# Eight-stage attention and FFN kernel: weight products and transfers around the first FFN reordered, rounding passes merged, casts moved, last group narrowed

## Chip, cores and metric

One Trainium2 chip, 8 cores, one launch. Each core works on 128 of the 256 rows of one of four batches and never waits for another core. The metric is the device time of the slowest core in microseconds (us), lower is better.

## What is computed

The input `x` has 4 x 256 rows of 256 features, the context 4 x 256 x 64. Eight residual stages follow one another, each on a layernorm of `x`:

```python
x = x + L0_xattn(layernorm(x), ctx)   # similarity to the context, softmax over 256
x = x + L0_ffn(layernorm(x))          # 16 experts x 176, top 4, and a shared expert of 704
x = x + L1_xattn(layernorm(x), ctx)   # 16 heads, latent attention with rope
x = x + L1_ffn(layernorm(x))          # ternary weights, activations rounded to 8 bits, hidden 1024
x = x + L2_xattn(ctx, layernorm(x))   # top-k similarity mask added to an adjacency
x = x + L2_ffn(layernorm(x))          # 8 small experts, top 2
x = x + L3_xattn(layernorm(x), ctx)   # 16 heads, latent attention
x = x + L3_ffn(layernorm(x))          # as L0_ffn, with normalized scores
```

In the rounded FFN `xq = clip(round(x / s), -128, 127)` with `s = max|x| / 127 + 1e-5`, and the same for the hidden activations. Both large FFNs multiply the 256 features with 2816 + 704 = 3520 gate columns and as many up columns, and the gated hidden with 3520 down rows.

## The kernel before, in words

Five engine programs and one DMA queue (`block.sync`, SP) are written by hand; each runs its own list in order, and semaphores link them. All transfers leave from the one SP list: what stands behind a waiting entry waits too.

**The large FFNs** (`ffn(f, stage)` on every engine, f = 0 and 1) take the hidden columns in `NG` = 7 groups of `GW` = 512; 7 x 512 = 3584, so the last group carries 64 columns of zeros. A group's gate and up matrices (1 MB) go into one of four slots of `ringGU`, its down matrix (0.5 MB) into `ringD`. Most groups are "split": ScalarE (ACT) casts gate and up to a rounded high part (`high`, line 1161), VectorE (DVE, line 912) and GpSimd (POOL, lines 1375, 1377 and 1368) compute the low parts into `WGr`, which has two buffers, and TensorE (PE) takes 12 matmuls of 512 columns (line 549). Group 0 of f = 0 and group 2 of f = 1 are "whole" (line 527, 8 matmul halves in the trace). Then come an activation (ACT), the product with the scores (`hidden`, DVE line 926), four transposes (line 559), a copy back (ACT line 1236) and the down product (line 567). In PE's list turn g holds gate and up of group g, a product step where there is one, the transposes of g-1 and the down product of g-2.

**Weight products.** `FUSE_STEPS[0]` are eight steps that multiply weights of L1_xattn with each other (per group of heads: part 0 is line 445, part 1 line 456); they depend on `rawB` alone. PE runs a step in `fuse`, ACT copies the result out in its own `fuse` (lines 1139 and 1144). They fill PE where it would otherwise wait. Steps 0 and 1 stand behind the first attention (`FUSE_FIRST`), steps 2 to 5 in turns 2 to 5 of the first FFN, step 6 after the transposes of L1_xattn's start and step 7 after its first query product (line 605): this start is called the fill here. `FUSE_BANKS` names the PSUM banks of each step, and a step waits until the last step in its bank is copied. `FUSE_STEPS[1]` are 20 steps of the same kind for L3_xattn, spread over the stages between.

**L1_ffn** (`quantized`): DVE centres `x`, takes the largest magnitude (line 1037), forms the scale, rounds by adding and subtracting 1.5 x 2^23 in two passes over the data (lines 1045 and 1048), PE transposes the bf16 result (line 733), and the same for the hidden (lines 1071, 1074, 750).

**L3_xattn** (`attention(1, 6)`): eight pairs of heads in a software pipeline. For pair t, DVE takes the maximum (line 985), scales it (line 990), ACT exponentiates (line 1280), DVE normalizes (lines 997, 998), PE transposes (line 660). In between ACT casts the first two groups of the last FFN (`high(1, 0, ...)`, `high(1, 1, ...)`, the latter at the turns in `SPLIT_AT`), and POOL computes their low parts as soon as a cast is there. `keep_clock` issues products that nothing reads.

## Time and profile before

| | us |
|---|---|
| three runs: lowest, median, highest | 225.36, 225.49, 225.50 |
| the profiled execution | 225.06 |
| its span, first to last instruction, slowest core | 223.5 |
| spans of the eight cores | 221.7 to 223.5 |
| busy in the span: PE, DVE, ACT, POOL | 196.9, 138.4, 116.6, 54.9 |
| DMA bytes read per core | 41.5 MB |

All times below are counted from the start of the span of core 0, the slowest one, unless another core is named. Between span and execution lie 1.56 us that no engine's row shows. Busy time of PE includes matmuls that wait for their weights, so it shows order and not peak use.

### The profile page before, as it was taken

What the parts mean: (1) busy time and instruction counts of PE and PEld (TensorE: products, weight loads), DVE (VectorE), ACT (ScalarE), POOL (GpSimd) and SP (SyncE); (2) the same over time, 40 slices, a digit from 0 to 9 for tenths busy, and PEclk for the clock granted to TensorE, in tenths of its full rate; (3) what the DMA queues carried; (4) which work ended last, traced back from release to release, by engine and by line L of the source; (5) the groups of instructions that cost most, each with busy time, mean ns of one, the idle gap of its engine ahead of it and who ended that gap; (6) DMA issues with size and microseconds to landing.
All of it is one profiled execution on the core that took longest, in us unless ns stands there. A gap on an engine that the chain in (4) does not pass through costs nothing.

```text
span 223.5 us, 4485 instructions; the slowest of 8 cores (221.7 to 223.5 us)
## 1 busy us (share of the span) xinstructions
PE 196.9 (88%) x1291; PEld 141.7 (63%) x1291; DVE 138.4 (62%) x387; ACT 116.6 (52%) x263; POOL 54.9 (25%) x42
## 2 busy tenths in 40 slices
PE   0987988999999989999899678996997889899995
PEld 0654457787888767877566455653664557488884
DVE  2350699968451548798667766337778446967720
ACT  2134559576234555775563746546765517456220
POOL 1001487777000000000001001054322002937300
PEclk9999999999999999999999999999599999999999
DMA  5999999999999999998914360000504100083200
GB/s 89 301 309 336 326 315 348 329 330 302 354 324 339 326 348 321 325 235 182 291 41 173 95 283 3 0 0 0 192 1 116 76 0 0 1 259 120 94 0 23
DMA packets 8615, 41.94 MB, mean 188 GB/s; under 512 B 1104, under 2 KB 1936, under 8 KB 6416
## 3 DMA queue, kind: packets, MB, share of 16 engines
q1 hardware_dynamic: 8592, 41.66, 58.8%
q8 instruction: 11, 0.18, 0.3%
q14 instruction: 12, 0.10, 0.1%
HBM read 41.53 MB, written 0.13 MB: 186 GB/s over the span
## 4 chain that ended last, share of the span: by engine, by line
PE 54%; DVE 14%; DMA 11%; issue 8%; ACT 6%; SPq 4%; DVEq 1%; POOL 1%; ACTq 0%; POOLq 0%
PE banks L567 11%; DMA ringGU<-in_w 11%; PE banks L549 10%; PE banks L648 4%; PE banks L605 3%; PE banks L559 3%; PE banks L670 3%; PE banks L678 3%; PE banks L660 3%; DVE WORK L985 3%; ACT WORK L1280 2%; PE banks L456 2%; DVE WORK L998 2%; PE banks L617 2%; PE banks L527 2%
## 5 line engine op out<-in xcount | busy, mean ns | idle before, releaser
L549 PE MATMUL banks<-WGr,XTr 128*128 128x512 f32 x144 | 37.8, 411 | 0.7 <-POOL WGr L1368 0.6
L1368 POOL TENSOR_TENSOR WGr<-ringGU,WGr 128x1024 fp32r<-128x1024 f32 x12 | 29.4, 2446 | 10.6 <-ACT WGr L1161 10.6
L549 PEld LDWEIGHTS banks<-WGr,XTr 128*128 128x128 f32 x144 | 26.8, 188 | 7.8 <-issue 2.0
L1161 ACT CAST WGr<-ringGU 128x1024 fp32r<-128x1024 f32 x24 | 24.6, 1045 | 10.3 <-DMA ringGU<-in_w 5.2
L567 PE MATMUL banks<-ringD,WORK 128*128 128x256 f32 x112 | 26.2, 379 | 0.0
L1386 POOL TENSOR_TENSOR rstd<-vare,minus_half 128x1 f32<-128x1 f32 x9 | 5.2, 583 | 70.4 <-ACT twork L1130 45.9
L567 PEld LDWEIGHTS banks<-ringD,WORK 128*128 128x128 f32 x112 | 20.3, 190 | 2.3
L1377 POOL TENSOR_TENSOR WGr<-ringGU,WGr 128x512 fp32r<-128x512 f32 x12 | 17.4, 1449 | 15.6 <-ACT WGr L1161 10.8
L1280 ACT ACTIVATE WORK<-banks,WORK,rstd 128x256 f32<-128x256 f32 x32 | 17.8, 560 | 5.6 <-DVE WORK L990 4.9
L998 DVE TENSOR_SCALAR WORK<-WORK 128x256 f32<-128x256 f32 x32 | 17.0, 530 | 3.8 <-DVE WORK L997 0.5
L985 DVE TENSOR_REDUCE WORK<-banks 128x2 f32<-128x512 f32 x16 | 11.0, 690 | 10.4 <-PE banks L648 9.3
L926 DVE SCALAR_TENSOR_TENSOR WORK<-banks,score,WORK 128x176 f32<-128x176 f32 (+12 forms) x46 | 14.5, 372 | 4.6 <-PE banks L549 3.0
L912 DVE TENSOR_TENSOR WGr<-ringGU,WGr 128x512 fp32r<-128x512 f32 x10 | 13.8, 1378 | 3.0 <-ACT WGr L1161 3.0
L648 PE MATMUL banks<-keys,queries 64*128 64x256 f32 x64 | 12.3, 461 | 2.7 <-ACT queries L1267 1.6
L660 PE MATMUL banks<-ident,WORK 128*128 128x128 f32 x64 | 11.0, 298 | 3.3 <-DVE WORK L998 1.8
L1386 POOL TENSOR_TENSOR small<-vare,plus_half 128x1 f32<-128x1 f32 x1 | 0.5, 548 | 52.4 <-DVE vare L802 52.4
L1236 ACT COPY WORK<-banks 128x512 f32<-128x512 f32 x14 | 8.1, 582 | 8.4 <-PE banks L559 8.3
L660 PEld LDWEIGHTS banks<-ident,WORK 128*128 128x128 f32 x64 | 7.7, 151 | 6.1 <-issue 6.0
L678 PE MATMUL banks<-PF,WORK 128*128 128x256 f32 x32 | 11.1, 429 | 0.1
L670 PE MATMUL banks<-WORK,values 128*64 128x128 f32 x128 | 11.0, 294 | 0.0
L1288 ACT COPY WORK<-banks 128x512 f32<-128x512 f32 x16 | 9.4, 585 | 2.2 <-PE banks L660 2.0
L456 PE MATMUL banks<-rawB 128*64 128x256 f32 x64 | 9.4, 418 | 1.0 <-ACT rotated L1139 1.0
(230 smaller groups left out, 353.2 us busy)
## 6 DMA issues: line engine op xcount, KB each, us to landing
ringGU<-in_w SPq DMA_DIRECT2D x14, 1024.0 KB, 8.6
ringD<-in_w SPq DMA_DIRECT2D x14, 512.0 KB, 13.0
rawB<-in_B SPq DMA_DIRECT2D x4, 960.0 KB, 24.6
rawB<-in_B SPq DMA_DIRECT2D x4, 896.0 KB, 12.2
rawA<-in_A SPq DMA_DIRECT2D x4, 896.0 KB, 13.2
ringGU<-in_w1ffn SPq DMA_DIRECT2D x3, 1024.0 KB, 17.1
rawA<-in_Wq SPq DMA_DIRECT2D x4, 512.0 KB, 12.3
rawA<-in_Kq SPq DMA_DIRECT2D x4, 384.0 KB, 14.1
```

Of the source, the lines that this page charges most:

```text
L549: last = mm(bank[:, :], XTr[:, x, k, :], WGr[:, m % 2, y, w, k * GW:(k + 1) * GW], start=(k == 0 and x + y == 0), stop=(k == KD - 1 and x ...
L567: last = mm(PB[6][:, 0:D], HT[:, n % 2, q * P:(q + 1) * P], ringD[:, ring_slot(f, g), q * D:(q + 1) * D], start=(g == 0 and q == 0), stop= ...
L648: last = mm(score_banks(l, t)[:, e, :], Q2[own, n % 2, :], keys[own, :], start=True, stop=True)
L660: last = tr(PB[7][:, (k * 2 + e) * P:(k * 2 + e + 1) * P], expw(l, t)[:, e, k * P:(k + 1) * P], ident[:, :])
L670: last = mm(PB[5][e * C:(e + 1) * C, 0:P], values[:, k, :], PT[:, n % 2, k, e, :], start=(k == 0), stop=(k == LT - 1))
L678: mm(PB[6][:, 0:D], CCT[:, n % 2, :], PF[:, t, :], start=(t == 0), stop=(t == PAIRS - 1)).then_inc(sem("y_done"), 1)
L985: most = v.tensor_reduce(nmx[:, n % 2, :], score_banks(l, t), AX.X, ALU.max, negate=True)
L998: last = v.tensor_scalar(expw(l, t)[:, e, :], expw(l, t)[:, e, :], einv[:, n % 2, e:e + 1], None, ALU.mult)
L1161: sc.copy(WGr[:, m % 2, 0, w, :], ringGU[:, ring_slot(f, g), w * KD * GW:(w + 1) * KD * GW]).then_inc(sem(("gate_high", "up_high")[w]), 1)
L1280: sc.activation(expw(l, t)[:, e, :], score_banks(l, t)[:, e, :], ACT.Exp, bias=nmr[:, n % 2, e:e + 1], scale=rstd[:, 0:1], accum_out=esum[ ...
L1368: g_.tensor_tensor(WGr[:, m % 2, 1, 1, :], ringGU[:, ring_slot(f, g), o:2 * o], WGr[:, m % 2, 0, 1, :].bitcast(F32), ALU.subtract)\
L1377: g_.tensor_tensor(WGr[:, m % 2, 1, 0, GW:2 * GW], ringGU[:, ring_slot(f, g), GW:2 * GW], WGr[:, m % 2, 0, 0, GW:2 * GW].bitcast(F32), ALU ...
```

## The change

1. SP list: the transfers of the first FFN go ahead of those of L1_xattn; `identb` is no longer loaded.
2. Product steps: none behind the first attention; steps 0 and 1 in turns 5 and 6 of the first FFN, steps 2 and 3 in turn 7, steps 4 to 7 in the fill. ACT's first gate cast of that FFN moves behind the cast of `x`.
3. The last group of both large FFNs is 448 columns wide in matmuls and vector operations (the transfers and casts keep 512).
4. L1_ffn: one rounding pass; the clip and the subtraction go into the copy out of PSUM behind an f32 transpose; one operation less in the scale. The Exp table is loaded between product copies and no longer at the end of the stage.
5. Router: the probabilities and the chosen ones lie in PSUM. The top-k loop reads `SIM` directly in its first round, so a copy (line 896) goes.
6. L3_xattn: the up cast of group 0 moves from turn 2 to the start; the casts of group 1 from turns 4 and 6 to 6 and 11. The last product step moves from ahead of the first query product to turn 1, in the place of a `keep_clock`.

```diff
+HIDDEN = E * FE + FS
-SPLIT_AT = (4, 6)
+SPLIT_AT = (6, PAIRS + 3)
+def width(g):
+    return min(GW, HIDDEN - g * GW)
...
+        odds, chosen = banks[:, 6, 320:320 + EX], banks[:, 6, 352:352 + E]
...
-        FUSE_FIRST, FUSE_FFN, FUSE_FILL = range(2), {2: range(2, 3), 3: range(3, 4), 4: range(4, 5), 5: range(5, 6)}, range(6, 8)
+        FUSE_FFN, FUSE_FILL = {5: range(1), 6: range(1, 2), NG: range(2, 4)}, range(4, 8)
-        FUSE_BANKS = [(5, 7), (7,), (5, 7), (7,), (5, 7), (7,), (5, 7), (6,)] + [(1,), (2,)] + \
+        FUSE_BANKS = [(5, 7), (7,), (5, 7), (7,), (5, 7), (6,), (5, 7), (6,)] + [(1,), (2,)] + \
...
             gate_up_group(0, 0)
-            b_weights(0, 0)
             load(mixing[:, :], "mixing", "mixing_loaded")
             gate_up_group(0, 1)
             down_group(0, 0)
             gate_up_group(0, 2)
             down_group(0, 1)
+            gate_up_group(0, 3)
+            down_group(0, 2)
+            gate_up_group(0, 4)
+            down_group(0, 3)
+            gate_up_group(0, 5)
+            b_weights(0, 0)
+            down_group(0, 4)
+            gate_up_group(0, 6)
             b_weights(0, 1)
-            down_group(0, 2)
-            load(identb[:, :].bitcast(U16), "identb", "late_loaded")
-            gate_up_group(0, 3)
+            down_group(0, 5)
+            a_weights(0, 0)
+            down_group(0, 6)
+            b_weights(0, 2)
             for dst, name in ((cosq[:, :, :], "cosq"), (sinq[:, :, :], "sinq")):
                 load(dst, name, "rope_loaded")
-            gate_up_group(0, 4)
-            down_group(0, 3)
-            b_weights(0, 2)
-            gate_up_group(0, 5)
-            down_group(0, 4)
-            gate_up_group(0, 6)
-            a_weights(0, 0)
-            down_group(0, 5)
             b_weights(0, 3)
-            down_group(0, 6)
             a_weights(0, 1)
...
-                fuse(0, FUSE_FIRST)
...
-                            last = mm(bank[:, :], XT[:, k, :], ringGU[:, ring_slot(f, g), (w * KD + k) * GW:(w * KD + k + 1) * GW],
+                            last = mm(bank[:, 0:width(g)], XT[:, k, :], ringGU[:, ring_slot(f, g), own:own + width(g)],
...
-                else:
-                    fuse(1, FUSE_LAST)
...
-                    if l == 1 and t in range(1, 4):
+                    if l == 1 and t == 1:
+                        fuse(1, FUSE_LAST)
+                    if l == 1 and t in range(2, 4):
                         keep_clock(WARM_FIRST_PAIRS, PB[5])
...
-                    last = tr(xqT[:, k * P:(k + 1) * P], XQ[:, k * P:(k + 1) * P], identb[:, :])
+                    last = tr(PB[0][:, k * P:(k + 1) * P], qt[:, k * P:(k + 1) * P], ident[:, :])
...
-                    link(v.tensor_tensor(pk[:, :], pr[:, 0:E], rest[:, :], ALU.subtract))
+                    link(v.tensor_tensor(chosen[:, :], odds[:, 0:E], rest[:, :], ALU.subtract))
...
+                left = twork
                 if r == 0:
                     dve.wait_ge(sem("sim_copied"), 1)
-                    for t in range(LT):
-                        picked(v.tensor_copy(twork[:, t, :], SIM[:, t, :]))
+                    left = SIM
...
+                v.tensor_scalar(var_eps2, mv[:, 1:2], 1e-5, 1e-10, ALU.add, ALU.mult).then_inc(sem("var_scaled"), 1)
...
-                link(v.tensor_scalar(amax, amax, 1.0 / 127.0, None, ALU.mult))
-                link(v.scalar_tensor_tensor(scaled, std, 1e-5, amax, ALU.mult, ALU.add))
+                link(v.scalar_tensor_tensor(scaled, amax, 1.0 / 127.0, std_eps, ALU.mult, ALU.add))
...
-                    v.tensor_scalar(XQ[:, k * P:(k + 1) * P], qt[:, k * P:(k + 1) * P], RNE + 127.0, RNE, ALU.min, ALU.subtract).then_inc(sem("xq_ready"), 1)
-                v.tensor_copy(XQT, PB[0][:, 0:P].bitcast(BF16).rearrange("p (k s) -> p k s", k=KD)).then_inc(sem("xqT_copied"), 1)
+                v.tensor_scalar(XQT, PB[0][:, 0:D].rearrange("p (k s) -> p k s", k=KD), RNE + 127.0, RNE, ALU.min, ALU.subtract).then_inc(sem("xqT_copied"), 1)
...
-                    v.tensor_scalar(hqb[:, half], hq2[:, half], RNE + 127.0, RNE, ALU.min, ALU.subtract).then_inc(sem("q_quant"), 1)
...
-                fuse(0, FUSE_FIRST)
-                high(0, 1, 0)
...
                 sc.copy(XTr[:, 0, :, :], XT[:, :, :]).then_inc(sem("xt_high"), 1)
+                if f == 0:
+                    high(0, 1, 0)
...
                 if l == 0:
                     fuse(0, FUSE_FILL[:1])
+                else:
+                    high(1, 0, 1)
...
-                    if l == 1 and t == 2:
-                        high(1, 0, 1)
...
-                fuse(1, FUSE_HIDDEN)
+                fuse(1, FUSE_HIDDEN[:2])
+                tables_for(ACT.Exp)
+                fuse(1, FUSE_HIDDEN[2:])
                 for half in range(2):
-                    sc.copy(hqT[:, half * 512:(half + 1) * 512], PB[half][:, 0:256].bitcast(BF16)).then_inc(sem("q_Tcopied"), 1)
+                    sc.activation(hqT[:, half * 512:(half + 1) * 512], PB[half][:, :], ACT.Copy, bias=-RNE).then_inc(sem("q_Tcopied"), 1)
                 fuse(1, FUSE_DOWN)
-                tables_for(ACT.Exp)
```

## Rows read from the trace of the kernel before

**Rows 1.** The page, part 2: GB/s of the DMA in 40 slices of 5.6 us
```profile
GB/s 89 301 309 336 326 315 348 329 330 302 354 324 339 326 348 321 325 235 182 291 41 173 95 283 3 0 0 0 192 1 116 76 0 0 1 259 120 94 0 23
```

**Rows 2.** Chain that ended last, first FFN and fill: start us, us, what
```profile
9.94 23.95 DMA ringGU<-in_w
...
36.65 0.63 PE banks L559 x4
37.28 1.73 PE banks L567 x8
39.01 2.80 PE banks L549 x12
41.81 1.01 PE banks L456 x8
...
62.63 3.47 PE banks L567 x16
...
67.71 0.90 PE banks L445 x16
```

**Rows 3.** Timeline, end of the first attention: start, us, engine, line, operation
```profile
14.74 1.73 PE L445 MATMUL banks<-rawB 64*96 64x64 f32 x16
...
15.50 0.48 DVE L814 TENSOR_SCALAR XN<-X,small 128x128 f32<-128x128 f32 x2
...
17.48 1.97 PE L456 MATMUL banks<-rawB 128*64 128x256 f32 x8 [1.00 <-ACT rotated L1139]
...
19.38 0.69 PE L421 MATMUL banks<-ident,XN 128*128 128x128 f32 x2
```

**Rows 4.** Timeline, weight loads (PEld) of the whole group and the next
```profile
21.53 0.55 PEld L527 LDWEIGHTS banks<-ringGU,XT 128*128 128x128 f32 x2
...
25.15 0.34 PEld L527 LDWEIGHTS banks<-ringGU,XT 128*128 128x128 f32 x1 [0.52 <-issue]
26.00 0.32 PEld L527 LDWEIGHTS banks<-ringGU,XT 128*128 128x128 f32 x1 [0.52 <-issue]
26.57 0.19 PEld L527 LDWEIGHTS banks<-ringGU,XT 128*128 128x128 f32 x1 [0.24 <-issue]
27.00 0.19 PEld L549 LDWEIGHTS banks<-WGr,XTr 128*128 128x128 f32 x1 [0.24 <-issue]
```

**Rows 5.** Timeline, first groups of the first FFN
```profile
26.51 2.26 DVE L873 TENSOR_TENSOR pk<-pr,rest 128x16 f32<-128x16 f32 x1
...
31.14 2.42 POOL L1368 TENSOR_TENSOR WGr<-ringGU,WGr 128x1024 fp32r<-128x1024 f32 x1
...
34.03 2.00 ACT L1161 CAST WGr<-ringGU 128x1024 fp32r<-128x1024 f32 x2 [3.25 <-DMA ringGU<-in_w]
```

**Rows 6.** Timeline, L1_ffn
```profile
121.66 0.15 DVE L1038 TENSOR_SCALAR small<-small 128x1 f32<-128x1 f32 x1
...
122.98 0.36 DVE L1048 TENSOR_SCALAR WORK<-WORK 128x128 bf16<-128x128 f32 x2
...
131.38 0.76 DVE L1074 TENSOR_SCALAR WORK<-WORK 128x512 bf16<-128x512 f32 x2
```

**Rows 7.** Timeline, start of L3_xattn
```profile
149.50 1.26 POOL L1377 TENSOR_TENSOR WGr<-ringGU,WGr 128x512 fp32r<-128x512 f32 x1
...
150.89 0.23 DVE L990 TENSOR_SCALAR WORK<-WORK,rstd 128x2 f32<-128x2 f32 x1 [0.18 <-DVE WORK L985]
...
153.55 2.35 POOL L1368 TENSOR_TENSOR WGr<-ringGU,WGr 128x1024 fp32r<-128x1024 f32 x1 [2.78 <-ACT WGr L1161]
153.71 2.33 DVE L998 TENSOR_SCALAR WORK<-WORK 128x256 f32<-128x256 f32 x1
```

**Rows 8.** Timeline of core 1: DVE, then POOL
```profile
162.78 0.62 DVE L990 TENSOR_SCALAR WORK<-WORK,rstd 128x2 f32<-128x2 f32 x1
...
162.11 1.26 POOL L1377 TENSOR_TENSOR WGr<-ringGU,WGr 128x512 fp32r<-128x512 f32 x1
```

**Rows 9.** Stretches: sum, PE, PEld, DVE, ACT, POOL busy, PEclk, DMA, GB/s
```profile
156.00:164.00 8.00, 7.81 (x40) 5.38 (x42) 6.48 (x17) 4.73 (x13) 2.54 (x2) 0.58 0.41 134
```

More of the change, by code:

```diff
@@ L78, in __call__ @@
         self.eng.wait_ge(self.sem, self.at)
+def width(g):
+    return min(GW, HIDDEN - g * GW)
 def expert_pieces(g):
-    edges = [e * FE for e in range(E + 1)] + [FT * P]
+    edges = [e * FE for e in range(E + 1)] + [HIDDEN]
     pieces = []
@@ L113, in build @@
         ident = sb("ident", [P, P])
-        identb = sb("identb", [P, P], BF16)
         ones = sb("ones", [P, P])
@@ L144, in build @@
         plus_half = sb("plus_half", [P, 1])
-        small = sb("small", [P, 24])
-        gsig, ghalf, gkeep, unused = (small[:, n:n + 1] for n in range(4))
+        small = sb("small", [P, 26])
+        gsig, ghalf, gkeep = (small[:, n:n + 1] for n in range(3))
+        unused = {ACT.Exp: small[:, 3:4], ACT.Silu: small[:, 25:26]}
         nmax, rsum, rinv, gexp = (small[:, n:n + 1] for n in range(4, 8))
         amax, xs, xr, sg, su, hmax, hs, hr, ys = (small[:, n:n + 1] for n in range(8, 17))
-        minus_rstd, half_rstd, rstd2, scaled, std, xsum, kept = (small[:, n:n + 1] for n in range(17, 24))
+        minus_rstd, half_rstd, rstd2, scaled, std_eps, xsum, kept, var_eps2 = (small[:, n:n + 1] for n in range(17, 25))
         pr = sb("pr", [P, EX])
-        pk = sb("pk", [P, E])
+        odds, chosen = banks[:, 6, 320:320 + EX], banks[:, 6, 352:352 + E]
         rest = sb("rest", [P, E])
@@ L558, in transposes @@
                     for q in range(GT):
-                        last = tr(PB[4][:, q * P:(q + 1) * P], hid[:, n % 2, q * P:(q + 1) * P], ident[:, :])
+                        rows = min(P, width(g) - q * P)
+                        last = tr(PB[4][0:rows, q * P:(q + 1) * P], hid[:, n % 2, q * P:q * P + rows], ident[:, :])
                     last.then_inc(sem("t_done"), 1)
@@ L566, in down @@
                     for q in range(GT):
-                        last = mm(PB[6][:, 0:D], HT[:, n % 2, q * P:(q + 1) * P], ringD[:, ring_slot(f, g), q * D:(q + 1) * D],
+                        rows = min(P, width(g) - q * P)
+                        last = mm(PB[6][:, 0:D], HT[0:rows, n % 2, q * P:(q + 1) * P], ringD[0:rows, ring_slot(f, g), q * D:(q + 1) * D],
                                   start=(g == 0 and q == 0), stop=(g == NG - 1 and q == GT - 1))
@@ L747, in quantized @@
                     pe.wait_ge(sem("q_quant"), half + 1)
-                    hT = PB[half][:, 0:256].bitcast(BF16)
                     for c in range(4):
-                        last = tr(hT[:, c * P:(c + 1) * P], hqb[:, half * 512 + c * P:half * 512 + (c + 1) * P], identb[:, :])
+                        last = tr(PB[half][:, c * P:(c + 1) * P], hq2[:, half * 512 + c * P:half * 512 + (c + 1) * P], ident[:, :])
                     last.then_inc(sem("q_T"), 1)
@@ L1037, in quantized @@
                 link(v.tensor_reduce(amax, qt, AX.X, ALU.max, apply_absolute_value=True))
[L1038 removed]
                 dve.wait_ge(sem("std_ready"), 1)
[L1041 removed]
+                link(v.scalar_tensor_tensor(scaled, amax, 1.0 / 127.0, std_eps, ALU.mult, ALU.add))
                 link(v.reciprocal(xr, scaled))
[L1043 removed]
                 for k in range(KD):
[L1045 to L1048 removed]
+                    v.tensor_scalar(qt[:, k * P:(k + 1) * P], qt[:, k * P:(k + 1) * P], xr, RNE, ALU.mult, ALU.add).then_inc(sem("xq_ready"), 1)
                 dve.wait_ge(sem("rstd_ready"), norms[0])
@@ L1068, in quantized @@
                 halves = [slice(c * 512, (c + 1) * 512) for c in range(2)]
-                taken = picks[0] + 1
                 for half in halves:
-                    picked(v.tensor_scalar(hq2[:, half], hq[:, half], hr, RNE, ALU.mult, ALU.add))
-                for c, half in enumerate(halves):
-                    dve.wait_ge(sem("picked"), taken + c)
-                    v.tensor_scalar(hqb[:, half], hq2[:, half], RNE + 127.0, RNE, ALU.min, ALU.subtract).then_inc(sem("q_quant"), 1)
-                dve.wait_ge(sem("g_ready"), 1)
-                v.tensor_scalar(gkeep, gsig, -0.5, 0.5, ALU.mult, ALU.add)
-                link(v.tensor_scalar(ghalf, gsig, 0.125, 0.125, ALU.mult, ALU.add))
+                    v.tensor_scalar(hq2[:, half], hq[:, half], hr, RNE, ALU.mult, ALU.add).then_inc(sem("q_quant"), 1)
+                dve.wait_ge(sem("g_halved"), 1)
                 dve.wait_ge(sem("aT_done"), 1)
@@ L1167, in tables_for @@
             def tables_for(func):
-                sc.activation(unused, minus_half[:, :], func)
+                sc.activation(unused[func], minus_half[:, :], func)
             def l0_attention():
@@ L1194, in ffn @@
                 sc.copy(XTr[:, 0, :, :], XT[:, :, :]).then_inc(sem("xt_high"), 1)
+                if f == 0:
+                    high(0, 1, 0)
                 act.wait_ge(sem("logits_max"), f + 1)
                 act.wait_ge(sem("rstd_ready"), 3 if f == 0 else 9)
-                sc.activation(pr[:, 0:E], PB[6][:, 0:E], ACT.Exp, bias=nmax, scale=rstd[:, 0:1], accum_out=rsum)
-                sc.activation(pr[:, E:EX], PB[6][:, E:EX], ACT.Exp, scale=minus_rstd).then_inc(sem("logits_exp"), 1)
+                sc.activation(odds[:, 0:E], PB[6][:, 0:E], ACT.Exp, bias=nmax, scale=rstd[:, 0:1], accum_out=rsum)
+                sc.activation(odds[:, E:EX], PB[6][:, E:EX], ACT.Exp, scale=minus_rstd).then_inc(sem("logits_exp"), 1)
                 if f == 0:
```

41 lines of the change are left out of this document (18 added, 23 removed).

## The prediction

> **What bounds the kernel now.** I read the page's DMA row first, then the chain of waits in order of time, then the timeline at each place that the chain or the change touches. In the DMA row the reader sees 300 to 350 GB/s without a hole up to about 90 us, about 326 GB/s on the whole [rows 1]: in the first third the kernel lives on transfers. The chain says where that is felt: it holds one long piece of DMA, the gate and up matrices of group 3, issued at 9.94 and landed at 33.9, and from 36.65 on only PE until the fill is over [rows 2]. So the first FFN waits for a transfer once, early; from group 3 on it is bound by PE's own list: per group 2.80 (gate, up), 0.6 (transposes), 1.73 (down) and a product step of 0.8 to 1.0. Ahead of that FFN the timeline shows `x` centred at 15.50 and its transposes only at 19.38, behind two product steps [rows 3]. In L3_xattn the chain passes from DVE to PE and back, and the timeline shows a normalization of 2.33 us that lies beside a POOL instruction [rows 7].
>
> **The change part by part.** Times are of core 0's profiled execution: 225.06 us, 1.56 of it outside the span. The median of the three runs is 225.49, 0.43 above, and I carry that over.
>
> *Start of the first FFN.* Steps 0 and 1 leave PE's list ahead of the transposes. `x` is centred at 15.50; at the next such place the transposes follow 0.43 behind the centring, which gives 15.93 against 19.38 [rows 3]: 3.45 us earlier. The cast that moves on ACT then stands behind the cast of `x` and still ends before the exponentials need ACT. Group 0's first weights were loaded at 21.53, 2.15 behind the transposes [rows 3, 4]; the same distance gives 18.1.
>
> *Clock in group 0.* Weight loads follow one another by 0.85 us up to 26.00, then by 0.57 and 0.43 [rows 4]: PE ran at the lower level (1.2 GHz) until about 26.3, 4.8 us into the group, then at 2.4 GHz. Eight matmuls took 5.47 us. No row shows the rise without the product steps ahead of it. Bounds: it keeps its distance to the group's start (nothing lost), or it keeps its moment, 26.3: then all eight run at 0.85 (6.8, 1.35 lost) and the next 1.4 us of work is done at half speed (0.7 lost), 2.05 in all. I take the first, because between 19.4 and 21.5 PE was half idle and the row still looks like a start from cold.
>
> *Groups 1 and 2.* From 21.53 to group 3's start at 39.01 lie 17.5 us [rows 2, 4]. PE's own work in it is 5.47 + 2 x 2.80 + 2 x 0.6 + 1.73 = 14.0, and a product step. In the new order 2.4 MB less (two `rawB` groups of 0.92, one down group of 0.52) stand ahead of group 3's matrices, at 326 GB/s 7.3 us: they land at 26.5, and the cast that waited 3.25 for them [rows 5] does not wait. What is late next is POOL: 1.26 and 2.42 for each group's low parts, in series, behind the casts [rows 5, 7]. I keep 0.9 of the waits: 14.9, a gain of 2.6; bounds 3.5 (PE alone) and 1.6 (one full POOL low part, 1.9, stays in the way). The router's subtraction that stood 2.26 beside a POOL instruction [rows 5] goes to PSUM and is cured, but `hidden` of group 0 has ACT's activation and two casts ahead of it anyway; I count nothing, and the 0.9 carries it. The dropped copy of `SIM` lies on DVE beside PE work.
>
> *Groups 3 to the end.* Before, three steps lay here; now four do (turns 5, 6, 7, 7): one more, 1.0. In turn 7 step 3 needs step 2's copy by ACT, in PE's own list; the same pair waited 1.00 before [rows 3]: another 1.0. The transposes of the last group and two down products queue behind that wait, and all of them are on the path. The last group saves 12 matmuls x 0.233 x 64/512 = 0.35. Together 1.65 lost. Transfers: up to group 6's gate and up 12.1 MB go first, 3.3 MB more than the 8.8 behind the landing at 33.9: about 44; PE wants them near 49, after 2.0 of casts and 2.4 of POOL: cover of less than 1 us on the up half. The first FFN then ends 3.45 + 2.6 - 1.65 = 4.4 earlier.
>
> *The fill.* It takes steps 4 to 7 in the place of 6 and 7: two more, 1.01 + 0.90 = 1.91 [rows 2], and PE is the chain there. `rawB` groups 2 and 3 and the rope tables now come behind the last down group on SP, which waits for the down product of group 2; 17.0 MB in all, landed near 59, wanted at 62 to 66. Net so far 2.49.
>
> *L1_ffn.* Gone from DVE's chain: one small operation (0.15 and its wait, 0.33 to the next) and the second pass, 0.36 for `x`, 0.76 for the hidden [rows 6]. Added: f32 transposes (two took 0.49 where two bf16 ones took 0.35) and a wider copy out, 0.1 each. The hidden's second pass was half covered by its first transposes. I take 0.7, bounds 0.3 and 1.0. The Exp table goes to where ACT waits anyway; the stage behind it is a run of PE work, so nothing.
>
> *L3_xattn.* Now POOL computes group 0's up part at 153.55 to 155.90, and DVE's second normalization is held until it ends: 2.33 for 0.35 [rows 7]. With the cast at the start POOL goes on from 150.7 to 153.1. But at 150.89 DVE has the scaling of the first maximum, 0.23 long [rows 7], and on core 1 the same operation was held to 0.62, to the end of a POOL instruction [rows 8]. So the hold moves ahead by one operation: the first exponentials start at 153.4 in place of 151.3, and their normalization ends at 155.7, about as now. Later the cast no longer stands in ACT's list between two pairs; I give 0.75 for that and 0.4 for turn 6, where POOL's two shorter pieces (2 x 1.26) take the place of one of 2.35. In turn 11 the last POOL piece meets the centring for the next stage: 0.4 lost. Net 0.75. Bounds: 2.7 (both holds gone) and -0.7 (a later start with nothing back).
> The Trainium skill ("GPSIMD Engine Reference", section Specifications) says that GpSimd's SBUF interfaces are shared with VectorE and contend with DVE instructions in a 2-port perf mode or with two SBUF inputs. It speaks against this part of the change: a cast moved early only picks another victim. The rows of cores 0 and 1 agree; by the page alone the sum would be the one above.
>
> *The last FFN.* 0.35 less for the narrow group. The router's operands in PSUM: no row has these forms; the nearest, copies of equal size from PSUM and SBUF, take the same. Nothing, bounds 0.1 gained and 0.3 lost.
>
> **Sum.** 4.4 - 1.91 + 0.7 + 0.75 + 0.35 = 4.29. Profiled execution 220.8, median 225.49 - 4.29 = 221.2.
>
> **The rivals.**
> *The holds really go and the clock stays up.* The first scaling just slips in ahead of POOL (0.17 us decide) and 2.7 comes in place of 0.75; between 156 and 164 the granted clock of core 0 was 0.58, after PE's waits for the held DVE [rows 9], and without them this stretch would give 1.5 more (core 3, at full clock there, is that much quicker over it). 221.2 - 1.95 - 1.5 = 217.8. Against it: POOL's next piece starts at 150.7, before DVE is there.
> *The clock rises at the old moment.* 2.05 lost: 223.3. For it: fewer PE instructions ahead. Against: the start from cold in rows 4.
> *The order of transfers gives nothing*, because POOL and ACT hold groups 1 and 2 as they do now: 2.6 lost, 223.8. Against: the 3.25 us of waiting were a transfer's.
> *Slower.* Without the steps PE stands idle from 15.2 to 15.9 and again until 18.1, and stays at 1.2 GHz through groups 1 and 2. Each us of full-speed work then costs one more; from forecast rise (22.9) to group 3's start lie about 9 us of such work, less the 0.9 of waits: 8 lost, 229. It decides from 4.3 us of work done at half speed, which is the middle of group 2's gate and up. Against: with the steps ahead it came 4.8 us into the group.
> The Trainium skill ("TensorE: Matmul & The Clock Gate", Part 1) says that the low rate is the default and that activity releases it. By that, taking work away can only delay the rise, which is these two rivals; their prices stand above, from rows.
>
> **How the numbers follow.** Forecast 0.57 (own range 220.0 to 222.7, the bounds of groups 1 and 2 and of L1_ffn), holds gone 0.15, clock at the old moment 0.13, transfers give nothing 0.08, slower 0.04, and 0.03 for several misses that add up to no change. 0.2% is about what a measurement of this kernel can tell from none. Faster 0.93, same 0.03, slower 0.04. The range takes in the rivals' times up to 223.8 and the bounds of L3_xattn downward: 218.0 to 223.8.
>
> **What would show it.** Transposes of stage 2 at 15.9 on core 0; the spacing of 0.85 ending near 22.9; group 3's gate at 33; a wait of about 1.0 on PE in turn 7; the first FFN's update at 61.8; the fill's first rope product (line 617) 2.5 earlier than 71.5; in L3_xattn a long line 990 and no line 998 of over 1.5 us until turn 6. Wrong would make it: a DMA piece in the chain after 30 us, or line 617 not earlier.

## The result, and the profile after

The changed kernel took 221.59 us (median of 4 runs, 221.54 to 222.03) against 225.50 before (4 runs, 225.36 to 225.54): a ratio of 0.9832, 95% interval 0.9815 to 0.9849, so 3.8 us faster, between 3.4 and 4.2. The forecast was 221.2, in a range of 218.0 to 223.8. The profiled execution took 221.59, its slowest core (core 5) spans 220.1 and core 0 spans 220.0; before it was 223.5 on both. In later series some cores were held near a granted clock of 0.86 for a whole execution, whichever kernel ran, so times are medians of runs without that, stage lengths come from cores with a mean clock of at least 0.96, and the kernels with the old transfers, the whole rows and the late table, which had no run without it, have stage lengths alone.

The time goes where the stages say. Each column is a difference of two starts in the timeline (line numbers before/after); forecast is what the prediction's sum had for the stretch.

| stretch | core 0 before | core 0 after | forecast | core 0 | mean of 8 cores |
|---|---|---|---|---|---|
| start to the transposes of stage 2 (L421/L424) | 19.38 | 16.21 | -3.45 | -3.17 | -3.69 |
| to the first FFN's update of `X` (L946/L948) | 46.82 | 46.95 | -0.95 | +0.13 | -0.29 |
| to the first rope product (L617/L620) | 5.33 | 7.45 | +1.91 | +2.12 | +2.04 |
| to the start of L1_ffn (L1029/L1031) | 47.73 | 48.08 | 0 | +0.35 | +0.36 |
| L1_ffn, to its output in `X` (L1083/L1077) | 15.09 | 14.01 | -0.70 | -1.08 | -1.08 |
| to the transposes of L3_xattn | 12.25 | 11.75 | 0 | -0.50 | -0.52 |
| L3_xattn, to the transposes of the last FFN | 35.74 | 34.56 | -0.75 | -1.18 | -0.57 |
| to the last update of `X` | 38.65 | 38.50 | -0.35 | -0.15 | -0.10 |
| sum | | | -4.29 | -3.48 | -3.85 |

The total agrees better than its parts: five terms are off by 0.35 to 1.1 on core 0, and they cancel in part. The first rope product (line 617/620) comes at 70.61, 0.92 earlier than before, where the forecast had 2.49; the stages behind it give 2.56 in place of 1.80. In the mean of the cores the two are 1.94 and 1.91. So the closeness of the total on core 0 is in part luck.

The timeline of core 0, start of the first FFN (start, us, engine, line, operation, and in brackets idle time before it and what ended it), answers to [rows 3, 4]:

```profile
15.78 0.48 DVE L816 TENSOR_SCALAR XN<-X,small 128x128 f32<-128x128 f32 x2
...
16.21 0.66 PE L424 MATMUL banks<-ident,XN 128*128 128x128 f32 x2 [0.68 <-DVE XN L816]
...
18.33 0.55 PEld L530 LDWEIGHTS banks<-ringGU,XT 128*128 128x128 f32 x2
...
22.80 0.26 PEld L530 LDWEIGHTS banks<-ringGU,XT 128*128 128x128 f32 x1 [0.52 <-issue]
23.30 0.19 PEld L530 LDWEIGHTS banks<-ringGU,XT 128*128 128x128 f32 x1 [0.24 <-issue]
23.73 0.19 PEld L552 LDWEIGHTS banks<-WGr,XTr 128*128 128x128 f32 x1 [0.24 <-issue]
```

The transposes now follow the centring by 0.43, and the group's weights the transposes by 2.12. The spacing of 0.85 ends between 22.80 and 23.30, 4.5 to 5.0 into the group: it kept its distance to the group's start (4.47 to the last load at that spacing, before and after), as the forecast had it, and did not keep its moment. That it fits to 0.01 is luck: over the eight cores that distance goes from 3.6 to 5.3 before (mean 4.6) and from 3.6 to 6.2 after (mean 4.8).

The chain of waits of core 0, first FFN (start us, us, what), answers to [rows 2]; its longest pieces, then the timeline rows that explain them:

```profile
31.23 1.74 PE banks L572 x8
33.52 11.50 DMA ringGU<-in_w
...
47.05 0.59 ACT WORK L1230
47.77 0.63 PE banks L563 x4
48.40 1.73 PE banks L572 x8
...
56.83 0.65 ACT rotated L1133 x2
57.73 1.08 PE banks L459 x8
```

```profile
31.62 2.00 ACT L1155 CAST WGr<-ringGU 128x1024 fp32r<-128x1024 f32 x2 [1.53 <-DMA ringGU<-in_w]
32.61 3.15 PE L552 MATMUL banks<-WGr,XTr 128*128 128x512 f32 x12
...
45.15 1.99 ACT L1155 CAST WGr<-ringGU 128x1024 fp32r<-128x1024 f32 x2 [5.00 <-DMA ringGU<-in_w]
...
47.05 0.58 ACT L1230 COPY WORK<-banks 128x512 f32<-128x512 f32 x1
...
47.77 0.63 PE L563 MATMUL banks<-ident,WORK 128*128 128x128 f32 x4 [1.27 <-ACT WORK L1230]
```

In the timeline group 3 starts at 32.61. The 39.01 before [rows 2] is the chain's count, in which a piece begins where the one before it ends; in that count it is 32.97 after (31.23 + 1.74; 33 forecast). In the timeline before, the row is this one, 6.05 later:

```profile
38.66 3.15 PE L549 MATMUL banks<-WGr,XTr 128*128 128x512 f32 x12
```

But a transfer is in the chain again, now group 6's: issued at 33.52, landed at 45.0, and the copy of the hidden of group 5 stands behind its cast in ACT's list, so PE waits 1.27. A DMA piece in the chain after 30 us is one of the two signs by which the prediction would be wrong; it came, and the update of `X` came at 63.16 in place of 61.8. Then comes the wait in turn 7 that the forecast put at 1.0 (0.99 to 1.15 on the eight cores). On cores 0, 1, 2, 5 and 6 PE waits 0.71 to 1.48 for the copy in turn 6; on cores 3, 4 and 7, where the cast starts at 42.8 to 43.4, none, and these three end at 214.5 to 215.5 against 216.7 to 217.5 (start of the last update).

L3_xattn on core 0, answers to [rows 7], and the granted clock there (stretch: sum, busy time of PE, PEld, DVE, ACT, POOL, PEclk, DMA share, GB/s), answers to [rows 9]:

```profile
148.58 2.35 POOL L1363 TENSOR_TENSOR WGr<-ringGU,WGr 128x1024 fp32r<-128x1024 f32 x1
148.69 2.26 DVE L992 TENSOR_SCALAR WORK<-WORK,rstd 128x2 f32<-128x2 f32 x1 [0.17 <-DVE WORK L987]
...
151.10 0.56 ACT L1276 ACTIVATE WORK<-banks,WORK,rstd 128x256 f32<-128x256 f32 x1 [2.39 <-DVE WORK L992]
...
152.74 1.22 PE L651 MATMUL banks<-keys,queries 64*128 64x256 f32 x4 [2.00 <-ACT queries L1263]
```

```profile
153.00:156.00 3.00, 3.00 (x14) 2.02 (x13) 1.57 (x7) 1.31 (x7) 0.00 (x0) 0.50 0.94 330
156.00:164.00 8.00, 7.90 (x63) 5.27 (x63) 5.53 (x17) 6.22 (x18) 0.76 (x1) 1.00 0.03 9
```

The scaling of two columns, 0.23 long by itself, takes 2.26 beside POOL's piece, on all eight cores (2.25 to 2.26). The first exponentials start 6.65 behind the transposes (4.67 before: 151.27 less 146.60). PE then idles 2.00, and the granted clock is 0.50 (1.2 GHz) for 3 us. The same wait, 1.95 and 1.96, cost no clock on cores 6 and 7.

### The profile page after: what moved, and what is told of

Read it like the earlier page. It is cut to its first block, busy times and chain, and to the rows that moved or that the text cites. A ratio compares the mean times of both kernels' runs of the same rounds, so it can differ in the third digit from the quotient of the medians.

```text
span 220.1 us, 4462 instructions; the slowest of 8 cores (217.1 to 220.1 us)
## 1 busy us (share of the span) xinstructions
PE 193.4 (88%) x1289; PEld 139.9 (64%) x1289; DVE 129.8 (59%) x381; ACT 117.3 (53%) x263; POOL 55.1 (25%) x42
## 4 chain that ended last, share of the span: by engine, by line
PE 61%; DVE 13%; issue 9%; ACT 7%; DMA 6%; POOL 1%; DVEq 1%; ACTq 0%; SPq 0%; POOLq 0%
PE banks L572 10%; PE banks L552 9%; DMA ringGU<-in_w 5%; PE banks L530 4%; PE banks L608 4%; PE banks L651 3%; PE banks L459 3%; PE banks L681 3%; PE banks L563 3%; PE banks L620 3%; PE banks L663 3%; ACT WORK L1276 3%; PE banks L673 2%; PE banks L634 2%; DVE WORK L987 2%
## 5 line engine op out<-in xcount | busy, mean ns | idle before, releaser
L552 PE MATMUL banks<-WGr,XTr 128*128 128x512 f32 (+1 forms) x144 | 36.7, 404 | 0.1
L1363 POOL TENSOR_TENSOR WGr<-ringGU,WGr 128x1024 fp32r<-128x1024 f32 x12 | 28.4, 2366 | 12.1 <-ACT WGr L1155 12.1
L572 PE MATMUL banks<-ringD,WORK 128*128 128x256 f32 (+1 forms) x112 | 26.6, 381 | 0.0
L1372 POOL TENSOR_TENSOR WGr<-ringGU,WGr 128x512 fp32r<-128x512 f32 x12 | 18.8, 1569 | 17.0 <-ACT WGr L1155 12.2
L572 PEld LDWEIGHTS banks<-ringD,WORK 128*128 128x128 f32 (+1 forms) x112 | 20.2, 190 | 2.8 <-issue 0.7
L914 DVE TENSOR_TENSOR WGr<-ringGU,WGr 128x512 fp32r<-128x512 f32 x10 | 12.7, 1272 | 7.9 <-ACT WGr L1155 7.9
L1000 DVE TENSOR_SCALAR WORK<-WORK 128x256 f32<-128x256 f32 x32 | 12.1, 379 | 3.8 <-DVE WORK L999 0.5
L1397 POOL TENSOR_TENSOR small<-small,plus_half 128x1 f32<-128x1 f32 x1 | 0.5, 547 | 54.9 <-DVE small L1037 54.9
L663 PE MATMUL banks<-ident,WORK 128*128 128x128 f32 x64 | 10.5, 289 | 2.3 <-ACT WORK L1284 1.6
L979 DVE TENSOR_TENSOR WORK<-banks,cosq 96x512 f32<-96x512 f32 x8 | 5.5, 684 | 9.1 <-PE banks L620 8.4
```

Source lines behind the costliest of these rows:

```text
L552: last = mm(bank[:, 0:width(g)], XTr[:, x, k, :], WGr[:, m % 2, y, w, k * GW:k * GW + width(g)], start=(k == 0 and x + y == 0), stop=(k == ...
L572: last = mm(PB[6][:, 0:D], HT[0:rows, n % 2, q * P:(q + 1) * P], ringD[0:rows, ring_slot(f, g), q * D:(q + 1) * D], start=(g == 0 and q == ...
L663: last = tr(PB[7][:, (k * 2 + e) * P:(k * 2 + e + 1) * P], expw(l, t)[:, e, k * P:(k + 1) * P], ident[:, :])
L1363: g_.tensor_tensor(WGr[:, m % 2, 1, 1, :], ringGU[:, ring_slot(f, g), o:2 * o], WGr[:, m % 2, 0, 1, :].bitcast(F32), ALU.subtract)\
L1372: g_.tensor_tensor(WGr[:, m % 2, 1, 0, GW:2 * GW], ringGU[:, ring_slot(f, g), GW:2 * GW], WGr[:, m % 2, 0, 0, GW:2 * GW].bitcast(F32), ALU ...
```

## The experiments

**Was it the early start or the transfers?** The first kernel takes the order of the transfers back and keeps the steps where they are now; the second takes the two steps (and their transfer) back to the front and keeps the order of the rest. The first listing is the new order in shorthand, without the lines that move away.

```diff
 gate_up_group(0, 0)
+b_weights(0, 0)
...
 down_group(0, 1)
+b_weights(0, 1); down_group(0, 2); gate_up_group(0, 3); rope tables; gate_up_group(0, 4)
+down_group(0, 3); b_weights(0, 2); gate_up_group(0, 5); down_group(0, 4); gate_up_group(0, 6)
+a_weights(0, 0); down_group(0, 5); b_weights(0, 3); down_group(0, 6)
```

> The changed kernel with one thing undone: the transfers are issued in the order of the kernel before (rawB groups and rope tables between the groups of the first FFN). Its steps, casts and rounding stay new. Theory: the earlier start is worth something only because the transfers came earlier with it. Then the transposes of stage 2 stay near 16.2 on core 0, but the cast of group 3 waits for matrices that land at 33 to 34, its gate starts at about 39.0 (32.6 in the changed kernel, 39.0 before), the update of X after the first FFN comes at about 68.0 (29.0 of work behind group 3's gate), and everything behind is as in the changed kernel: 4.8 us slower than it, 226.4, which is 0.9 slower than the kernel before. Rival: the casts and POOL set the pace of groups 1 and 2 as well, so most of the start's 3.2 us is kept: group 3's gate at about 36, time 223.5.

Core 0 of its profiled execution, timeline, and the stretches with the granted clock:

```profile
33.04 1.99 ACT L1155 CAST WGr<-ringGU 128x1024 fp32r<-128x1024 f32 x2 [6.13 <-DMA ringGU<-in_w]
...
35.66 1.09 PE L563 MATMUL banks<-ident,WORK 128*128 128x128 f32 x4 [4.14 <-ACT WORK L1230]
36.54 3.62 PE L572 MATMUL banks<-ringD,WORK 128*128 128x256 f32 x8
39.60 4.03 PE L552 MATMUL banks<-WGr,XTr 128*128 128x512 f32 x12
```

```profile
31.00:35.60 4.60, 0.51 (x3) 0.08 (x1) 1.42 (x5) 2.56 (x4) 1.38 (x1) 0.90 0.98 326
35.60:42.60 7.00, 6.94 (x21) 5.74 (x22) 5.74 (x20) 4.35 (x7) 6.75 (x4) 0.58 1.01 331
```

The transposes of stage 2 stay early (15.65 on core 0), the cast of group 3 waits 6.13 for its matrices, and PE, which was early for nothing, idles 4.14 and comes back mostly at half the clock (0.58 granted over the next 7 us): eight down products take 3.62 in place of 1.89. Group 3's gate starts at 39.60, 0.94 later than in the kernel before. The first FFN's update comes at 68.6 to 70.3 on cores 0, 1, 6 and 7 (61.5 to 64.0 on the same cores of the changed kernel), whose spans are 225.5 to 227.1: slower than the kernel before (221.7 to 223.5). The theory's place is right and its size 0.6 to 2.3 short; on core 0 (1.7 short) the half clock is enough to account for it: transposes, down products and gate take 1.09, 3.62 and 4.03 where they took 0.63, 1.89 and 3.15 before, while the cast came only 1.0 earlier (33.04 for 34.03). The loss of clock that the prediction's slower rival put into groups 1 and 2 shows here behind them, brought about by a late transfer.

```diff
+FUSE_FIRST, FUSE_FFN, FUSE_FILL = range(2), {NG: range(2, 4)}, range(4, 8)
-FUSE_FFN, FUSE_FILL = {5: range(1), 6: range(1, 2), NG: range(2, 4)}, range(4, 8)
...
```

> The changed kernel with product steps 0 and 1 and their transfer (rawB group 0) put back ahead of the first FFN; the order of the other transfers, two steps in the last turn and four in the fill stay. Theory: the transposes of x come 3.5 later again (19.4 in place of 16.0 in the mean), but the first FFN has two steps less (1.9) and its group 6 no transfer to wait for any more (1.3 on five cores), so that the update of X comes only 0.3 to 0.6 later and the time is 222.0: the early start by itself is nearly worthless, and the gain is the transfers'. Rival: PE's early start is the gain, and the 3.5 come back in full on top of what the steps save elsewhere: 223.5 or more.

223.28 (4 runs), ratio to before 0.9917, interval 0.9889 to 0.9944. Between the two theories, nearer the rival: the transposes come at 19.46 in the mean (16.0), the first FFN takes 44.98 (46.5), and the update comes 1.9 later. So of the start's 3.5 about 1.9 reach the end of the FFN, and only if the transfers come earlier as well.

**The two waits inside the first FFN.** One kernel exchanges two transfers, the other gives step 3 another bank.

```diff
-b_weights(0, 0); down_group(0, 4); gate_up_group(0, 6); b_weights(0, 1)
+down_group(0, 4); gate_up_group(0, 6); b_weights(0, 0); b_weights(0, 1)
```

> The changed kernel with two transfers exchanged: the gate and up matrices of group 6 go ahead of rawB group 0. Theory: the wait of group 6 in the first FFN (ACT's cast idle 5.0 on the transfer, and PE 0.7 to 1.5 on the copy of the hidden that stands behind that cast, on the five cores where the matrices land after 44.4) is owed to the 0.96 MB ahead of them, 2.9 us of transfer. Then that cast starts at about 42, PE has no wait for the copy, the update of X comes about 1.4 earlier on those five cores, and the time is about 220.2. Rival: the wait only changes its place, since rawB group 0 now lands at 44.5 to 46 and the first product step (45.6 on core 0) waits for it in PE's list: gain of 0.5 or less, 221.2.

221.12 (3 runs, 221.01 to 221.28), ratio 0.9801, interval 0.9743 to 0.9858. The first FFN takes 45.60 to 46.37, 45.85 in the mean (46.5); on core 2, which waited 0.86 in the changed kernel, the transposes follow the step at once:

```profile
46.60 0.90 PE L448 MATMUL banks<-rawB 64*96 64x64 f32 x16
47.43 0.66 PE L563 MATMUL banks<-ident,WORK 128*128 128x128 f32 x4
```

No core waits for that copy any more, so the wait was the transfer's place in the queue; core 6 waits 0.18 for `rawB` in its place, as the rival had it. The stage gained 0.7 in the mean; the theory's 1.4 on five cores would be 0.9. Its longest core takes 46.37; in every profile that keeps the changed kernel's order of transfers some core takes 47.1 to 49.0. The time is the rival's (221.2), and its interval overlaps the changed kernel's, so the stage carries the verdict, not the time.

```diff
-FUSE_BANKS = [(5, 7), (7,), (5, 7), (7,), (5, 7), (6,), (5, 7), (6,)]
+FUSE_BANKS = [(5, 7), (7,), (5, 7), (3,), (5, 7), (6,), (5, 7), (6,)]
```

> The changed kernel with one number changed: product step 3 (turn 7 of the first FFN) writes a PSUM bank of its own, and so needs no copy of step 2 first. Theory: the wait of 1.00 that PE shows there is on the path, since the last transposes and 16 down products stand behind it; the stretch from the transposes of x to the update of X falls by 1.0, to 44.6 on the cores without a wait for group 6 (45.6 now); everything behind is the same. Rival: the wait is taken over by the next one in the list (the copy of the last group's hidden, which stands behind the step's copies on ACT): gain under 0.3.

On cores 3, 5 and 6, which do not wait in turn 6, the first FFN takes 44.55 to 44.71 (45.6). Turn 7 on core 6, where L459 now stands right behind L448:

```profile
54.18 0.90 PE L448 MATMUL banks<-rawB 64*96 64x64 f32 x16
55.01 1.08 PE L459 MATMUL banks<-rawB 128*64 128x256 f32 x8
```

The wait of 1.00 was on the path in full, and it came from a shared bank, not from data. The time does not show it: 221.79 (1 run) is no less than the changed kernel's, because on the slowest core PE waits 1.89 in turn 6 for the copy behind group 6's cast, and the first FFN takes 47.07 there.

**L3_xattn: which of the moved casts pays?** Three kernels: group 0's cast back, group 1's casts back, and the held operation given to ACT.

```diff
+                    if l == 1 and t == 2:
+                        high(1, 0, 1)
-                else:
-                    high(1, 0, 1)
```

> The changed kernel with one cast put back: in L3_xattn ACT casts the up half of group 0 behind the first pair's exponentials, as in the kernel before. Theory: POOL's piece then holds the second normalization of pair 0 (about 2.3) in place of the first scaling of the maximum (2.26 now), and the stage takes about 0.6 more in the mean of the cores (34.67 before, 34.10 now) and up to 1.2 on the slowest: 222.2. Rival: what the stage gained is the granted clock's doing and not the cast's; then the stage stays within 0.2 of 34.1 in the mean: 221.6.

```diff
-SPLIT_AT = (6, PAIRS + 3)
+SPLIT_AT = (4, 6)
```

> The changed kernel with the other two casts of L3_xattn put back: group 1's gate and up halves are cast in turns 4 and 6, as before, and no longer in turn 6 and behind the last pair; the cast of group 0 stays at the stage's start. Theory: what the stage gained comes from here, not from group 0's cast: POOL's piece of 2.35 falls beside the pairs again (a normalization of about 2.3 in turn 6, two of 1.1 to 1.4 in turn 4), and on cores at full clock the stage takes 34.1 to 34.5 in place of 33.35. Rival: the pairs have room for these holds, and the stage stays within 0.2 of 33.35 on such cores.

With group 0's cast back the time is 222.25 (5 runs, 220.97 to 222.51; ratio 0.9834, interval 0.978 to 0.9889), and the stage takes 33.60 in the mean, less than the 34.10 of the changed kernel. The normalization is held again on core 0, and the first scaling is not:

```profile
147.56 0.23 DVE L992 TENSOR_SCALAR WORK<-WORK,rstd 128x2 f32<-128x2 f32 x1 [0.18 <-DVE WORK L987]
...
150.22 2.34 POOL L1363 TENSOR_TENSOR WGr<-ringGU,WGr 128x1024 fp32r<-128x1024 f32 x1 [2.74 <-ACT WGr L1155]
150.38 2.33 DVE L1000 TENSOR_SCALAR WORK<-WORK 128x256 f32<-128x256 f32 x1
```

Cores without a loss of clock in this stage tell the two moves apart: 34.24 to 34.29 before, 34.08 to 34.18 with group 1's casts back, 33.37 with both moved (cores 6 and 7 of the changed kernel), 33.50 to 33.54 with group 0's cast back. So group 1's casts give 0.75 and group 0's cast 0.15, and the latter costs more than that on the six cores that lose clock behind PE's wait of 2.00 (34.0 to 34.6). The theory of the first of these kernels, a stage longer by 0.6, falls, and so does its rival, 34.1; its time of 222.2 came about in other stages (46.7 in the first FFN). The second's holds: on core 3 a normalization of 2.38 lies beside POOL's piece at 162.72. Its time, 223.04 in one run, was not forecast.

```diff
-                    if l == 1:
+                    if l == 1 and t:
                         link(most)
-                        if t == 0:
+                        if t == 1:
                             dve.wait_ge(sem("rstd_ready"), norms[0])
...
-                    if l == 0:
+                    if l == 0 or t == 0:
                         sc.activation(nmr[:, n % 2, :], ...)
```

> The changed kernel with one small operation on another engine: in L3_xattn the maximum of pair 0 is scaled by ACT and not by DVE. Theory: the start of the first exponentials (151.1 on core 0) is set by DVE's scaling, which POOL's piece holds for 2.26; with ACT doing it, they start at about 149.1, the first normalization is then held for about 1.1 until POOL's piece ends at 150.9, and the stage is 1.0 to 1.5 shorter: 220.3. Rival: the hold only moves on to the normalization, and the transposes of pair 0 and the pairs behind it stay where they are, since PE waits for the same end of POOL: gain under 0.3, 221.5.

220.2 (2 runs, 220.05 and 220.38), ratio 0.976, interval 0.9687 to 0.9833; the stage takes 31.66 to 31.72 on all eight cores. On core 0:

```profile
146.62 2.34 POOL L1363 TENSOR_TENSOR WGr<-ringGU,WGr 128x1024 fp32r<-128x1024 f32 x1
146.71 0.29 ACT L1273 ACTIVATE WORK<-WORK,rstd 128x2 f32<-128x2 f32 x1
...
147.10 0.56 ACT L1276 ACTIVATE WORK<-banks,WORK,rstd 128x256 f32<-128x256 f32 x1
...
149.17 0.35 DVE L1000 TENSOR_SCALAR WORK<-WORK 128x256 f32<-128x256 f32 x1
```

The hold did not move on, as both theories had it: by the time DVE reaches the normalization, POOL's piece is over. The gain is 1.67 on cores at full clock (33.37 to 31.70) and 2.4 in the mean, since PE no longer idles there and no core loses clock in this stage.

**The narrow group and the table.** In the first kernel the last down product runs over whole rows, in the second the Exp table is loaded where it was.

```diff
-                        rows = min(P, width(g) - q * P)
+                        rows = P
                         last = mm(PB[6][:, 0:D], HT[0:rows, ...
```

> The changed kernel with the last down product of either FFN over all 128 rows (the upper 64 meet rows of the weights that are zero), while gate and up stay at 448 columns. Theory: the narrow group brought 0.15 in the last FFN in place of the 0.35 that its 12 matmuls save, because the two weight loads of 64 rows are not ahead of their matmuls (0.33 of idle in front of them); with whole rows the last FFN falls from 38.50 to 38.30 and the first FFN by the same 0.2. Rival: the 0.2 is the wait for the narrower transposes or copies; then 38.50 stays.

The last FFN takes 38.29 to 38.31 on cores 1, 2, 6 and 7 (38.48 to 38.50 on six cores of the changed kernel; two of eight take 0.46 more in either), and the first FFN 45.42 at the least, where it was 45.63. The weight loads at the end, changed kernel (core 0), then this one (core 6):

```profile
213.47 2.89 PEld L572 LDWEIGHTS banks<-ringD,WORK 128*128 128x128 f32 x14
216.70 0.29 PEld L572 LDWEIGHTS banks<-ringD,WORK 64*128 64x128 f32 x2 [0.33 <-issue]
```

```profile
210.49 3.32 PEld L572 LDWEIGHTS banks<-ringD,WORK 128*128 128x128 f32 x16
```

Sixteen whole loads run in one unbroken row; two of 64 rows cost 0.33 of idle time ahead of them.

```diff
 fuse(1, FUSE_HIDDEN[:2])
-tables_for(ACT.Exp)
...
 fuse(1, FUSE_DOWN)
+tables_for(ACT.Exp)
```

> The changed kernel with the Exp table's load put back behind L1_ffn's last copies on ACT. Theory: the load stands ahead of the row sums of the router's input again and delays the normalization's factor by 0.7, but PE's fill work covers most of that: the stretch from L1_ffn's end to the transposes of L3_xattn goes from 11.75 to about 11.95. Rival A: the whole 0.5 that this stretch gained comes from the table: 12.25. Rival B: nothing of it does, as the prediction had it: 11.75.

On the two cores at full clock (4 and 5) the stretch behind L1_ffn takes 12.26: rival A. Core 5:

```profile
134.56 1.28 ACT L1163 ACT_TABLE_LOAD   x1
135.86 0.20 ACT L1163 ACTIVATE small<-minus_half 128x1 f32<-128x1 f32 x1
135.97 0.40 ACT L1124 ACTIVATE twork<-XN 128x257 f32<-128x257 f32 x1
```

The row sums wait for the table, 1.3 behind the start of the centring (134.63), and with them the normalization's factor and everything behind it. From L1_ffn's output in `X` it is 4.92 to the row sums and 9.55 to the last write of `a`, which PE transposes next, on both cores; in the changed kernel (core 0) it is 3.85 and 8.51. So 1.0 comes through to `a`, but only 0.5 to the end of the stretch. The changed kernel, core 0:

```profile
140.86 0.35 DVE L1101 SCALAR_TENSOR_TENSOR a<-a,small,score 128x128 f32<-128x128 f32 x1
140.95 1.13 PE L431 MATMUL banks<-keys 128*128 128x256 f32 x4
...
141.91 0.27 PE L778 MATMUL banks<-ident,a 128*128 128x128 f32 x1
```

`a` is ready at 141.21 and PE takes it 0.70 later, on all eight cores (0.14 and 0.15 with the late table): now L431 stands ahead of it, products that nothing reads. No run leaves them out here, so what that would give is not shown.

**The 0.36 lost in the first cross attention.** On all eight cores of the changed kernel one normalization starts 0.46 late, behind nothing but its own reciprocal; the kernel before has no such row in that stage.

```diff
-        small = sb("small", [P, 26])
+        small = sb("small", [P, 34])
...
+            for n in range(26, 34):
+                v.memset(small[:, n:n + 1], 0.0)
```

> The changed kernel with eight tiny writes to unused columns at the very head of DVE's list, where it waits for the first transfer anyway; nothing else differs. Theory: the pauses of 0.3 to 0.6 that DVE shows between two operations of which the second waits only for the first (one of 0.46 in the first cross attention of the changed kernel, on all eight cores at the same instruction though not at the same time; two of 0.30 and 0.48 at other places of the kernel before) belong to the place in DVE's instruction list, not to the operations. Then the pause of 0.46 leaves that normalization and shows some eight instructions earlier, or is lost in a wait, and that stage takes 47.7 again in place of 48.08. Rival: it belongs to these two operations or to what runs beside them; then it stays where it is, and so does 48.08.

The row before the shift (changed kernel) and after it, both core 0:

```profile
95.97 0.35 DVE L1000 TENSOR_SCALAR WORK<-WORK 128x256 f32<-128x256 f32 x1 [0.46 <-DVE WORK L999]
```

```profile
95.72 0.69 DVE L981 TENSOR_TENSOR WORK<-banks,cosq 96x512 f32<-96x512 f32 x1 [0.42 <-DVE wstat L957]
```

The pause left the normalization on every core; three operations earlier a wait of 0.24 became one of 0.42. The stage falls to 47.92, not to 47.7, and L1_ffn, where a pause of 0.32 now shows, takes 14.22 or 14.38 in place of 14.01. So the pause does not belong to the two operations, and the rival falls. That it goes with the place in DVE's list is not shown in full: it moved by three operations and not by eight, and since `small` grew by eight columns, tiles may lie elsewhere in SBUF as well, which no run separates from the longer list. What the pause is stays open. The time was 224.54 in one run, beside 226.20 for the kernel before. The Trainium skill ("Runtime: NRT & Kernel Launch", section Instruction fetch mechanics) says that the sequencer refills an engine's instructions in blocks of 256 and that a crossing is mostly hidden; no run here shows that this is the pause.

**All that paid, together**, beside the changed kernel once more:

> The changed kernel with the four things that the runs so far showed to pay: group 6's gate and up matrices ahead of rawB group 0, product step 3 in a bank of its own, the last down product over whole rows, and the scaling of pair 0's maximum in L3_xattn on ACT. Theory: each acts in its own stage and they add up: first FFN 44.4 on cores without a transfer wait (45.6 less 1.0 less 0.2), L3_xattn 31.7, last FFN 38.3; slowest core about 1.0 + 0.2 + 1.3 + 2.5 + 0.2 = 5.2 earlier than in the changed kernel: 216.4. Rival: with PE quicker the transfers of the first FFN become late again (groups 4 and 5 already waited 0.2 to 1.2 on them in ACT's list), and the first FFN gives 1 less: 217.5.

> The changed kernel once more, unaltered, as the measure for the other kernels of this series on the same chip: 221.6, with stages in the mean of the cores as in its first profile (46.5 for the first FFN, 34.1 for L3_xattn, 38.6 for the last FFN). All theories expect the same of it.

The combination took 217.47 (3 runs, 217.31 to 217.67), ratio 0.967, interval 0.9622 to 0.9719; the changed kernel in the same series 222.3 (2 runs), ratio 0.988, interval 0.983 to 0.9931. The combination beats both kernels, by 4.8 the changed one. First FFN 44.34 to 44.86, L3_xattn 31.66 to 31.69, last FFN 38.3 on six cores. It is 1.1 above the theory and at the rival's number, 217.5, though each stage came out as the theory had it. Of the 1.1, 0.7 is the measure it started from (222.3 here, not 221.6); the gain of 4.8 is 0.4 short of the 5.2. The slowest core is also the one that starts last (transposes at 17.02, 15.56 to 16.76 on the others). The rival's late transfers are there but cost little: on core 2, the slowest, step 0 waits 0.17 for `rawB` in PE's list.

```profile
46.89 0.90 PE L448 MATMUL banks<-rawB 64*96 64x64 f32 x16 [0.17 <-DMA rawB<-in_B]
```

## Why the prediction was right, and where not

- **The start** (-3.45 forecast, -3.69 in the mean) held, and so, in the mean of the cores, did the distance from the group's start to full pace.
- **Groups 1 and 2** (-2.6): 38.66 - 32.61 - 3.17 = 2.88 on core 0, between the forecast and the bound "PE alone" (3.5); POOL, named as late next, costs PE 0.21 there. The run with the old transfers shows that this term and the first hang together: with the transfers late there is nothing of either, and the clock takes more. The prediction added them as if independent, which is right only for the change as a whole.
- **Groups 3 to the end** (+1.65): 3.01 on core 0 (38.66 to 66.20 is 27.54, 32.61 to 63.16 is 30.55), and 1.27 of that is the wait in turn 6, which the sum did not have. The step that failed is "cover of less than 1 us on the up half". The landing was put at 44 and came at 45.0; but the wait was looked for at PE's gate and up, and it came a step earlier, through ACT's list, where the copy of the previous group's hidden stands behind the late cast. The pair in turn 7 cost the 1.00 that was forecast.
- **The fill** (+1.91): +2.04 to 2.12.
- **L1_ffn** (-0.7, bounds 0.3 to 1.0): -1.08, under-sized. About 0.2 of it is a DVE pause of 0.30 in the kernel before that no row has now (the shifted kernel brings it back, 14.22); the other 0.9 is inside the bounds.
- **"The stage behind it is a run of PE work, so nothing"** failed: 0.5 came from the Exp table. The run of PE work contained L428, matmuls on `keys` whose result nobody uses and which only keep the engine busy; they were counted as work that hides a delay. With the table late, PE takes `a` 0.14 behind its last write, so ACT and DVE set the end there, and the delay comes through.
- **L3_xattn** (-0.75): the hold moved ahead by one operation exactly as put, 2.26 for 0.23, and the first exponentials started 2.0 later. The net was right in size and wrong in its source: it was credited to group 0's cast, which gives 0.15 at best, and belongs to group 1's. The Trainium skill ("GPSIMD Engine Reference", section Specifications) says that GpSimd shares its SBUF interfaces with VectorE, with contention for DVE instructions in a 2-port perf mode or with two SBUF inputs. The 2.26 agrees that such a hold exists; in which mode the held operation ran, no row shows. The same scaling on ACT took 0.29 beside POOL's piece and was not held.
- **The narrow group** (-0.35 per FFN): -0.15, mis-sized by the 0.2 that the 64-row weight loads take back.
- **The first cross attention** (0): +0.36, a pause between two DVE operations of which the kernel before has no row.
- **The rivals**: none came true as a whole. Full pace at its old moment, excluded by 23.3 against 26.3; transfers that give nothing, excluded by group 3 at 32.61 for 38.66; holds that go, excluded by L992 at 2.26.

## What to carry to other kernels

In this kernel an early start was worth what the first late transfer left of it: move the transfers with the work, and follow every instruction that stands behind the late one in its engine's list, not only the engine that uses the data. Where an operation on the path is held beside another engine's, see whether it is small enough to give to a third engine before moving the large one. Do not count matmuls whose result nobody reads as work that hides a delay.

## What the runs showed of the hardware

- PE at the start of the first FFN works at half pace (0.85 between weight loads, 0.43 later) for 4.5 to 5.0 us on core 0, while the profile's granted clock for just that stretch is 1.00, before (21.5 to 26.2) and after (18.3 to 23.2). The prediction called it the lower level of the clock; the rows show the pace alone, and the clock column shows only later losses, as the 0.50 and 0.58 above. After:

```profile
18.30:23.20 4.90, 4.90 (x8) 2.18 (x8) 2.59 (x14) 3.77 (x9) 3.26 (x2) 1.00 0.97 336
```

- Two weight loads of 64 rows right behind loads of 128 rows came with 0.33 of idle time ahead of them, and 0.2 of it was on the path; sixteen loads of 128 rows ran unbroken. The Trainium skill ("TensorE: Matmul & The Clock Gate", Part 3) says in its list of what overlaps that a load overlaps matmuls in flight only when its row group differs, and in the text above that list also when it goes to the background weight buffer. The sixteen loads, all of the same 128 rows, do not fit the list by itself, and there the measurement decides; whether the buffer explains them, no run here shows.
- A pause of 0.46 between two DVE operations, on all eight cores, left them when eight tiny writes stood at the head of DVE's list; three operations earlier a wait of 0.24 became one of 0.42.
